# Statistics in two groups of 16 chunks, and a new order of the mask and statistics steps in the start stage

## What was changed

The statistics of an x tile are made in two groups of 16 chunks; sums of squares come in pairs; on VectorE `texp_evac(0)` goes ahead of three evacuations of y, two mask reductions come later, and one of the second mask goes ahead of `fin_stat(3)`; the rstd broadcast, the LoRA rows and the LoRA start of x tile 2 come one step (or two chunks) later.

```diff
             if g == 0 and t > 0:
                 eng.wait_ge(fin_d, NF * t)
-            for kc in range(8 * g, 8 * g + 8):
+            for kc in range(16 * g, 16 * g + 16):
...
-            if j in (9, 11, 13):
-                stat_group(0, (j - 9) // 2)
-            if j in (9, 11):
-                sq_sum(0, (j - 9) // 2)
+            if j == 10:
+                stat_group(0, 0)
+            if j == 12:
+                sq_sum(0, 0)
+                sq_sum(0, 1)
...
                 if j == 0:
-                    stat_group(t - 1, 3)
+                    stat_group(t - 1, 1)
...
                     stat_group(t, 0)
-                if j == 13:
-                    stat_group(t, 1)
+                if j == 14:
                     sq_sum(t, 0)
-                if j == 14:
-                    stat_group(t, 2)
                     sq_sum(t, 1)
...
             if j == 1:
-                stat_group(2, 3)
+                stat_group(2, 1)
...
-            if j == 10:
+            if j == 11:
                 bcast_rstd(2)
-            if j == 13:
+            if j == 14:
                 zw_rows(2)
-        y_chunks(1, 0, 4)
+        y_chunks(1, 0, 6)
         lora_start(2)
         lora(3, 2, False).then_inc(y_cl, 1)
-        y_chunks(1, 4, 12)
+        y_chunks(1, 6, 12)
         mask_sum(0)
         y_chunks(1, 12, 32)
         eng.wait_ge(texp_d, 1)
         stat_group(3, 0)
-        y_chunks(2, 0, 8)
+        y_chunks(2, 0, 16)
         stat_group(3, 1)
         sq_sum(3, 0)
-        y_chunks(2, 8, 16)
-        stat_group(3, 2)
         sq_sum(3, 1)
-        y_chunks(2, 16, 24)
-        stat_group(3, 3)
-        y_chunks(2, 24, 32)
+        y_chunks(2, 16, 32)
+        s_chunks(0, 0, 0, 8)
         sq_sum(3, 2)
-        s_chunks(0, 0, 0, 8)
         sq_sum(3, 3)
         s_chunks(0, 0, 8, 16)
         transposes(3)
...
                 if t == 3 and j == 13:
-                    texp_evac(0)
                     wm_mult(0, 0)
...
+                if t == 3 and j == 11:
+                    texp_evac(0)
                 if t == 3 and 11 <= j <= 13:
                     y_evac(j - 11, 2)
...
-                if t == 3 and j in (3, 5):
-                    mask_red(0, (j + 1) // 2)
+                if t == 3 and j in (6, 8):
+                    mask_red(0, j // 2 - 1)
         y_evac(3, 2)
         wm_mult(0, 2)
         wm_mult(0, 3)
+        mask_red(1, 0)
         fin_stat(3)
...
-        for q in range(4):
+        for q in range(1, 4):
             mask_red(1, q)
...
         wm_mult(1, 1)
+        wm_mult(1, 2)
         s_evac(0, 2)
-        wm_mult(1, 2)
         wm_mult(1, 3)
```

## What the kernel has to compute

```python
xn = layernorm(x)                                  # x: 16384 x 4096 in all, no gain or bias
s  = xn @ (W * blockmask).T                        # a 32x32 block counts if its int32 mask sums to > 0
y  = xn @ W_base.T + b_base                        # W, W_base: 4096 x 4096
z  = einsum('th,erh->ter', xn, lora_A[active])     # 4 experts of rank 8
alpha = softmax(log(prior[active] + 1e-12) + (xn @ router_W.T + router_b)[active])
g  = silu(y + einsum('teo,te->to', einsum('ter,eor->teo', z, lora_B[active]) * 2, alpha))
out = x + s * g
```

## Where the time went without the edit

| | |
|---|---|
| time, median of 3 | 1883.07 us (lowest 1882.32) |
| the profiled execution | 1882.47 us, span 1880.9 us |
| spans of the 8 cores | 1872.5 to 1880.9 us |
| TensorE busy | 1827.9 us (97%) |
| VectorE busy | 1253.2 us (67%) |
| ScalarE, GpSimd busy | 278.9 us, 390.2 us |
| TensorE busy in 141 to 188 us | 39.37 of 47 us, granted clock 0.93 |
| TensorE busy in 1000 to 1200 us | 199.0 of 200 us, granted clock 1.00 |

### Its profile

The page is one execution under the profiler, slowest core; times in us unless marked ns, Lnnn a source line. Parts: engine busy times, 40 slices in busy tenths (PEclk is TensorE's granted clock), DMA queues, the critical chain, the costliest instruction groups (busy, mean ns, idle before and its releaser), DMA issues.

```text
span 1880.9 us, 27333 instructions; the slowest of 8 cores (1872.5 to 1880.9 us)
## 1 busy us (share of the span) xinstructions
PE 1827.9 (97%) x8812; PEld 830.9 (44%) x8988; DVE 1253.2 (67%) x2033; ACT 278.9 (15%) x321; POOL 390.2 (21%) x344
## 2 busy tenths in 40 slices
PE   4898999999999999999999999999999999999999
PEld 2343444444444444444444444444444444444444
DVE  3466565676676667676667677667667666767664
ACT  2444100111111111111111110111111111111110
POOL 3331321122121121111212111212112212211221
PEclk8999999999999999999999999999999999999999
DMA  9994585554455544455554455555445554445550
GB/s 144 149 176 115 157 253 190 153 145 131 152 160 158 162 148 134 137 168 158 160 154 128 141 157 168 157 151 147 135 147 161 158 161 148 134 138 168 157 157 34
DMA packets 103100, 284.61 MB, mean 151 GB/s; under 512 B 11824, under 2 KB 12208, under 8 KB 102960
## 3 DMA queue, kind: packets, MB, share of 16 engines
q1 hardware_dynamic: 53136, 193.22, 35.3%
q10 hardware_dynamic: 37584, 67.36, 11.1%
q0 software_dynamic: 12240, 22.29, 8.0%
HBM read 271.55 MB, written 33.55 MB: 162 GB/s over the span
## 4 chain that ended last, share of the span: by engine, by line
PE 92%; DMA 3%; issue 2%; DVE 2%; POOL 1%; ACT 0%; DVEq 0%; ACTq 0%; POOLq 0%
PE pb L516 44%; PE pb L537 41%; PE pb L408 2%; DMA xn<-xa 2%; DMA wbuf<-wbp 1%; PE pb L428 1%; PE pb L439 1%; PE pb L474 1%; PE pb L417 1%; PE pb L528 0%; POOL xres L1270 0%; DVE pooled L769 0%; DVE gbuf L919 0%; ACT gbuf L1189 0%; PE pb L453 0%
## 5 line engine op out<-in xcount | busy, mean ns | idle before, releaser
L516 PE MATMUL pb<-xn,wbuf 128*128 128x512 bf16 x3980 | 879.7, 379 | 5.4 <-DVE wbuf L797 0.8
L537 PE MATMUL pb<-xn,wbuf 128*128 128x512 bf16 x3509 | 776.3, 379 | 4.2 <-issue 0.5
L516 PEld LDWEIGHTS pb<-xn,wbuf 128*128 128x128 bf16 x4064 | 394.6, 98 | 472.8 <-issue 2.6
L537 PEld LDWEIGHTS pb<-xn,wbuf 128*128 128x128 bf16 x3584 | 346.1, 98 | 416.2 <-issue 6.3
L1270 POOL TENSOR_TENSOR xres<-xres,gbuf 128x512 f32<-128x512 f32 x127 | 190.3, 1498 | 730.0 <-DVE gbuf L937 724.4
L719 DVE TENSOR_TENSOR sb<-wbuf 128x512 f32<-128x512 bf16 x224 | 211.7, 945 | 157.2 <-ACT wbuf L1166 117.6
L1264 POOL TENSOR_TENSOR gbuf<-gbuf,rbc 128x512 f32<-128x512 f32 x128 | 151.8, 1187 | 653.9 <-ACT gbuf L1189 653.8
L1189 ACT ACTIVATE gbuf<-gbuf,cf_sb 128x512 f32<-128x512 f32 x128 | 92.0, 721 | 853.1 <-DVE gbuf L923 845.9
L1166 ACT CAST wbuf<-stage 128x1024 bf16<-128x1024 f32 x112 | 116.3, 1041 | 594.4 <-issue 518.4
L797 DVE TENSOR_TENSOR wbuf<-stage,texp 128x1024 bf16<-128x1024 f32 x128 | 158.2, 1239 | 2.6 <-DMA stage<-wp 1.6
L722 DVE TENSOR_TENSOR sb<-sb 128x256 f32<-128x256 f32 x224 | 141.7, 633 | 24.0 <-DVE sb L719 0.9
(11 more groups left out here) (118 smaller groups left out, 447.0 us busy)
## 6 DMA issues: line engine op xcount, KB each, us to landing
stage<-mkp SPq DMA_DIRECT2D x128, 512.0 KB, 4.7
stage<-wp SPq DMA_DIRECT2D x128, 512.0 KB, 4.6
stage<-wbp SPq DMA_DIRECT2D x112, 512.0 KB, 4.6
xres<-xa ACTq DMA_DIRECT2D x128, 256.0 KB, 3.2
out<-xres ACTq DMA_DIRECT2D x127, 256.0 KB, 2.5
xn<-xa POOLq DMA_DIRECT2D x64, 256.0 KB, 9.6
wbuf<-wbp POOLq DMA_DIRECT2D x12, 256.0 KB, 11.5
stage<-wbp POOLq DMA_DIRECT2D x4, 256.0 KB, 10.1
```

The costliest lines, as they stand in the source:

```text
L516: mm = eng.matmul(bank("s", i, t)[:], w[:, kc * 128:(kc + 1) * 128], xq(t, kc), start=kc == 0, stop=kc == NK - 1)
L537: mm = eng.matmul(bank("y", i, t)[:], w[:, kc * 128:(kc + 1) * 128], xq(t, kc), start=False, stop=kc == NK - 1)
```

## Timing with the edit

About level: a run takes 0.47% less time than it did.

| | before | after |
|---|---|---|
| median of 6 runs | 1882.69 us | 1873.47 us |
| the profiled execution | 1882.47 us, span 1880.9 | 1874.11 us, span 1872.6 |
| spans of the 8 cores | 1872.5 to 1880.9 us | 1863.2 to 1872.6 us |
| TensorE busy in 170 to 200 us | 23.83 us, granted clock 0.89 | 28.21 us, granted clock 1.00 |

The kernel is 9.2 us faster, a ratio of 0.9953 with a 95% interval of 0.9940 to 0.9966: real, and well inside 2%. On each side one of the six runs was a slow one (2261.28 and 2023.49 us); the ratio leaves these two out, and without them the medians are 1882.32 and 1873.08 us. The slowest core of the profile is core 0 before and core 4 after.

What follows compares the result with a forecast made beforehand. TensorE, busy for 97% of the span, was taken to bound the kernel; some 11 us won by the transposes, less a new wait of about 3 us, net about 7.5 us, gave 1875.5 us, range 1871 to 1881.

Steps and rivals of the forecast that it cites:

- The stop and its slow stretch: TensorE's wait for texp on the last x tile (5.85 us) and slow matmuls behind it: about 8 us, at most half left.
- The waits at the rstd broadcast: Moving the rstd broadcast one step later, mask reductions out of VectorE's way, takes most of its 1.18 us wait.
- Merging groups and pairs: In the statistics, five new pairs of sums save about 1.5 us, half as many half-width switches 0.5 to 1 us.
- The new wait at the transposes: VectorE, late with a mask reduction (1.2 us) ahead of the statistics copy (0.69), makes TensorE wait about 3 us.
- some 11 us by then: Total gain on TensorE by the transposes, which started at 198.14 us before, without the new wait there.
- The way to the other side: Late mask, clock lowered by the new wait, or squares awaiting paired sums holding up first tiles: all given back, 1885 us.

## Afterwards

### Why the prediction was right, and where it was off

The forecast was 1875.5 us, a gain of about 7.5; measured were 1873.47 us and 9.2.

**The main cause is the place of one small VectorE instruction.** TensorE could not start the statistics of the last x tile until VectorE had written the mask factors `texp` (0.28 us of work). In the kernel before, that instruction stood behind two evacuations of y and two pairs of squares (the third evacuation came behind it already), and TensorE stood for 5.85 us; then it ran at half clock for some 4 us more, which cost another 2.1. With that instruction alone moved forward the kernel took 1874.33 instead of 1882.40 us, 8.1 us less; with everything of the change but that it took 1879.66, 6.2 us more than the changed kernel.

**The stop and its slow stretch were priced at about 8 us: right.** Measured, the stretch from the first mask sum to the transposes shrank by 7.98 us in the kernel with that single move; over the eight cores the same stop cost 7.3 to 8.6 us, with a median of 7.7. The wait was expected to fall to half a microsecond at most, and 0.59 was left in the changed kernel.

**The waits at the rstd broadcast and the LoRA start of x tile 2 went entirely.** Most of the first (1.18 us) had been expected to go, and the second (0.28 us) was not in the sum. The stretch from the transposes of x tile 2 to the first mask sum fell from 16.97 to 15.29 us.

**Merging groups and pairs was put at 2 to 2.5 us: right by the piece, too much in the sum.** A merge saves 0.11 us and a new pair 0.28 (last section), 2.3 us for the eight and five of the change. But with the merging alone the kernel took 1881.06 us, 1.3 less and within its interval of no change; between the fixed points of TensorE's work that follow the transposes of x tile 2 it saved 0.9 us (median of eight cores). Together with the early `texp` it is turned into waits: between the first mask sum and the transposes TensorE has 19.5 us of work after the change (21.32 less the waits of 0.59 and 1.20) and 20.4 with the single move, which has no wait there. The 0.9 us saved, and 0.9 more, go into waiting for VectorE. From the transposes of x tile 2 to mask sum 3 the whole change is just 0.16 us ahead of the single move on the slowest cores, and 0.4 by the median of eight.

**The new wait at the transposes was put at about 3 us and is 1.20: the step that missed.** Its mechanism was right. With the mask reduction that was put ahead of the copy moved back behind it, the wait is gone on all eight cores. By the forecast's own times (TensorE near 187 us, the transposes at 190.5 to 191) the wait was even 3.5 to 4 us; TensorE came at 187.7, and the transposes started at 188.89, 9.25 us sooner than before where 7.5 were forecast. Without the wait the forecast had some 11 us by then, and 10.5 were measured; so most of the error of the forecast is this one term. The size was wrong because I took VectorE to be free at 188.5 to 189.5 us, with little change from before, and it began the mask reduction at 186.93. It was 0.9 us ahead at the end of pair 11's squares (172.10 against 173.03), and between there and the end of the last multiply it needed 14.9 us instead of 16.5. VectorE's timeline before:

```profile
173.92 0.93 DVE L923 TENSOR_TENSOR gbuf<-gbuf,rbc 128x512 f32<-128x512 f32 x1
174.78 1.37 DVE L809 TENSOR_TENSOR sqx<-xres 128x512 bf16<-128x512 bf16 x1
...
176.91 1.06 DVE L923 TENSOR_TENSOR gbuf<-gbuf,rbc 128x512 f32<-128x512 f32 x1
```

and after:

```profile
173.19 0.70 DVE L917 TENSOR_TENSOR gbuf<-gbuf,rbc 128x512 f32<-128x512 f32 x1
173.81 0.41 DVE L803 TENSOR_TENSOR sqx<-xres 128x512 bf16<-128x512 bf16 x1
...
174.99 0.80 DVE L917 TENSOR_TENSOR gbuf<-gbuf,rbc 128x512 f32<-128x512 f32 x1
```

The same three instructions take 3.36 us in one and 1.91 in the other, by how they fall against GpSimd's multiplies (last section). This part I hadn't counted.

That reduction was not needed where the change put it: with it moved back, the distance from the transposes of x tile 2 to mask sum 3 was 111.2 to 112.2 us on seven cores, where the cores of the changed kernel have 112.4 to 113.4; on the eighth the weights came late instead (113.6). The kernel took 1872.21 us, too close to 1873.47 for the times to show the gain.

**What was not foreseen: 0.8 us given back later.** Putting the third weight multiply of s tile 1 ahead of an evacuation delays the mask reductions behind it, and TensorE waits 1.70 us at the third mask sum where it waited 0.32 (1.2 to 1.7 us on seven of eight cores; before, 0.3 on six and 1.7 on two). With the order put back this wait is 0.3 us on seven cores, but on most of them the weights come late by nearly as much, and the time doesn't move (1874.47 us). The 0.8 us are those of the slowest cores; by the median of eight cores this stretch grew by 0.3 us.

**The rest.** On the slowest cores, from the transposes of x tile 2 on, the distances between fixed points of TensorE's work add up to 7.86 us less: 1.68 and 7.06 won, 0.07 and 0.81 given back. By the median of eight cores they add up to 8.5 less. These transposes themselves start 0.51 us sooner. With 7.86 that makes 8.4, and the spans of the profiled executions differ by 8.3. The last 0.9 us of the medians' 9.2 stay open: the cores of one execution differ by 9 us in span, and their waits for the first loads differ from run to run.

The way to the other side that was named, a late mask, a clock that drops again or first tiles held up by the paired sums, did not come: VectorE began the mask reduction ahead of the copy without a wait, behind TensorE's waits of 0.59 and 1.20 us the granted clock stayed at 1.00, and the waits for the first loads were 29.3 us in all against 29.7.

### What to carry to other kernels

Look for the short instruction that a bottleneck engine waits for, and see what stands ahead of it in its own engine's order. Moving 0.28 us of work forward was worth 8.1 us here, while less work on the bottleneck engine (2.3 us by the piece) brought 1.3 us alone, and next to nothing once VectorE was the one that set the pace. Price such a wait with the slow matmuls that follow it, not by the wait alone (5.85 us became 8). When the waiting is gone, the next engine is close behind: putting one of the weight multiplies back took away a wait of over a microsecond, and most cores got it back at the following buffer. Read more than the slowest core before judging such a step: with the mask reduction put back, that core lost at the next buffer what it had won, and the seven others kept their 1.1 us.

### What the runs showed of the hardware

- **The clock.** Behind a stop of 5.85 us the granted clock was 0.50 for some 4 us (180.15 to 184.4); behind one of 5.93 us 0.50 over 3.6 us. Behind 0.59 and 1.20 us it was 1.00. The same stop, 5.76 to 5.85 us on the eight cores of the kernel before, cost 7.3 to 8.6 us in all: the first eight full-width matmuls behind it took 2.49 us on one core and 3.59 on another, and 1.90 us at full clock.
- **VectorE behind GpSimd.** Additions of two bf16 tiles of 128x512 take 0.42 us alone; these two, started while GpSimd multiplies, take 1.19 us. Before, on VectorE and on GpSimd:

```profile
171.84 1.19 DVE L814 TENSOR_TENSOR xres<-xres,gbuf 128x512 bf16<-128x512 bf16 x1
...
178.41 1.19 DVE L814 TENSOR_TENSOR sqx<-sqx,xres 128x512 bf16<-128x512 bf16 x1
```

```profile
170.03 2.73 POOL L1264 TENSOR_TENSOR gbuf<-gbuf,rbc 128x512 f32<-128x512 f32 x2 [0.40 <-ACT gbuf L1189]
...
178.06 1.26 POOL L1264 TENSOR_TENSOR gbuf<-gbuf,rbc 128x512 f32<-128x512 f32 x1 [0.63 <-ACT gbuf L1189]
```

GpSimd ends at 172.76 and 179.32 us, VectorE's additions at 173.03 and 179.60: both 0.27 to 0.28 us behind. They look held rather than slowed. The Trainium skill, "SBUF — State Buffer", section "Who interferes with whom", says that a VectorE instruction with two SBUF inputs and a GpSimd instruction that reads SBUF exclude each other, and that whichever started first keeps the port to its end; these rows agree.
- **Half-width statistics.** Two groups of 8, each apart, hold TensorE for 0.98 us each (before, 134.71 to 135.69 us), one of 16 for 1.85 (after, 134.63 to 136.48): 0.11 us less per merge. A pair of sums of squares takes 0.34 us to the next matmul (140.90 to 141.24), a lone one 0.31 (138.84 to 139.15): 0.28 us less per pair.
